# Short GpSimd instructions for the table work, an earlier start on VectorE, and another order of the first transfers

**Trace summary.** How to read it: one execution, slowest core, us unless ns; L and a number is a source line. 1 busy time by engine, 2 the same in 40 slices (tenths; PEclk the granted TensorE clock), 3 DMA queues, 4 the chain that set the end, 5 groups by cost and what they waited for, 6 DMA issues and landing times.

```text
span 697.2 us, 13027 instructions
## 1 busy us (share of the span) xinstructions
PE 621.3 (89%) x4614; PEld 379.4 (54%) x4615; DVE 458.9 (66%) x620; ACT 375.0 (54%) x513; POOL 103.9 (15%) x103
## 2 busy tenths in 40 slices
PE   0789776978988999299999999999999999999996
PEld 0223222324322232167777777777777777777774
DVE  3587749784777886146666666666666666666664
ACT  2589976967767786034444444444444444444442
POOL 2990099960200000000000000000000000000000
PEclk9999979999999999779999999999999999999998
DMA  5598958886899997848999999999999999999982
GB/s 132 189 266 274 313 161 232 255 261 198 232 308 312 308 324 256 313 166 273 298 293 311 301 298 293 308 303 299 300 295 307 300 300 310 297 302 293 311 213 121
DMA packets 64879, 188.73 MB, mean 271 GB/s; under 512 B 10377, under 2 KB 15441, under 8 KB 64849
## 3 DMA queue, kind: packets, MB, share of 16 engines
q1 hardware_dynamic: 64448, 188.25, 85.1%
q10 hardware_dynamic: 400, 0.10, 0.1%
HBM read 118.43 MB, written 67.80 MB: 267 GB/s over the span
## 4 chain that ended last, share of the span: by engine, by line
PE 71%; DMA 10%; DVE 8%; SPq 6%; issue 2%; ACT 2%; DVEq 0%; ACTq 0%
PE psum L983 48%; PE psum L965 8%; PE psum L918 8%; DMA x_scratch<-xt 6%; PE psum L906 6%; DVE xs L764 4%; DVE xt L772 2%; SPq L293 2%; SPq L308 2%; SPq L288 1%; DMA len_i<-in_itok_B_dram 1%; DMA k_bounce<-k_raw 1%; PE psum L928 1%; DMA xt<-in_x_dram 1%; SPq L300 1%
## 5 line engine op out<-in xcount | busy, mean ns | idle before, releaser
L983 PE MATMUL psum<-toep,xs 128*128 128x256 f16 (+3 forms) x2688 | 346.6, 289 | 0.0
L983 PEld LDWEIGHTS psum<-toep,xs 128*128 128x128 f16 x2688 | 247.5, 98 | 88.2 <-issue 2.0
L648 ACT ACTIVATE xs<-psum 128x512 f16<-128x512 f32 x128 | 76.9, 601 | 194.8 <-PE psum L965 194.8
L604 ACT ACTIVATE hid<-psum,bias_all 128x1024 f32<-128x1024 f32 x128 | 135.6, 1109 | 55.6 <-PE psum L908 54.9
L832 DVE SCALAR_TENSOR_TENSOR xs<-psum,xs 128x512 f16<-128x512 f32 x128 | 87.8, 686 | 102.7 <-ACT hid L652 102.7
L918 PE MATMUL psum<-hid,w_sb 128*64 128x512 f32 x512 | 126.4, 612 | 9.3 <-DVE xt L772 4.1
L906 PE MATMUL psum<-xs,w_tab 64*128 64x512 f16 x384 | 98.6, 393 | 34.4 <-DVE xs L764 17.6
L772 DVE SCALAR_TENSOR_TENSOR xt<-psum,b_col,xt 128x1024 f32<-128x1024 f32 x64 | 82.0, 1281 | 69.9 <-PE psum L918 69.9
L764 DVE SCALAR_TENSOR_TENSOR xs<-xt,channel_scale,xs 128x1024 f16<-128x1024 f32 x64 | 107.6, 1683 | 2.0 <-ACT xs L588 2.0
L908 PE MATMUL psum<-xs,w_second 64*128 64x512 f16 x384 | 98.7, 393 | 0.0
L906 PEld LDWEIGHTS psum<-xs,w_tab 64*128 x384 | 32.0, 96 | 119.1 <-issue 90.9
(11 more groups left out here) (109 smaller groups left out, 199.5 us busy)
## 6 DMA issues: line engine op xcount, KB each, us to landing
toep<-k_halves SPq DMA_DIRECT2D x64, 768.0 KB, 7.3
xt<-in_x_dram SPq DMA_DIRECT2D x64, 512.0 KB, 5.2
x_scratch<-xt SPq DMA_DIRECT2D x128, 256.0 KB, 4.0
xt<-x_scratch SPq DMA_DIRECT2D x64, 512.0 KB, 5.7
out_dram<-xt SPq DMA_DIRECT2D x64, 512.0 KB, 3.8
w_second<-w_tab SPq DMA_DIRECT2D x64, 32.0 KB, 4.6
ws_raw<-in_L_cond_W_sess_dram SPq DMA_DIRECT2D x1, 256.0 KB, 8.0
k_bounce<-k_raw SPq DMA_DIRECT2D x1, 256.0 KB, 5.3
```

Of the source, the lines that this page charges most:

```text
L604: nc.scalar.activation(hid[:, s % 2, j, :], flat(hid_banks(s, j)), ACT.Gelu, bias=bias_all[:, bass.ds(2 * p + j, 1)], scale=UNSCALE).then_ ...
L648: nc.scalar.activation(u_hi[:, s % 2, q * (NB // 2):(q + 1) * (NB // 2), :].rearrange("p k b -> p (k b)"), turn_bank(q), ACT.Copy, scale=S ...
L983: ins = M(out_cols, stationary[u], table(half, begin, begin + width), start=start and n == 0, stop=stop and n == 2)
```

**Timings so far.**

| what | value |
|---|---|
| median of 3 runs | 694.65 us (694.43 to 696.57) |
| profiled execution, its time | 699.32 us |
| its span in the trace | 697.2 us |
| TensorE busy | 621.3 us (89%) |
| VectorE busy | 458.9 us (66%) |
| ScalarE busy | 375.0 us (54%) |
| GpSimd busy | 103.9 us (15%) |
| mean granted TensorE clock | 0.975 |
| HBM rate over the span | 267 GB/s |

**Task.**

```python
# first layer
xm  = x * (arange(64) < channel_counts[:, None])[:, :, None]
h   = gelu(einsum('bct,bch->bht', xm, W_sess[session_ids]) + b_sess[session_ids][:, :, None])
out = einsum('bht,hs->bst', h, W2) + b2[None, :, None]
x   = x + out * (arange(T) < seq_lens[:, None])[:, None, :]
# second layer: K is 64 channels x 1024 times
dtA = (-exp(log_A_real) + 1j * A_imag) * exp(log_dt)[:, None]
Ct  = C * (exp(dtA) - 1) / A
K   = 2 * einsum('hn,hnl->hl', Ct, exp(dtA[:, :, None] * arange(1024))).real
y   = causal_convolution(x, K) + x * D[:, None]        # by FFT in the reference
x   = x + y * (arange(T) < length[:, None])[:, None, :]
```

**Modification.** Three things are changed. GpSimd's operations on the tables of 1536 columns are issued as four of 384, those on the products of 2048 columns as eight of 256 (the same elements, in the same order of operations). VectorE makes the low halves of the first two pairs before it reads the shortest length, and converts the lengths later. The first transfers are reordered: the weights `ws_raw` go first on ScalarE's queue, the loads of x directly behind two of the small loads on SyncE's, and the two tensors of lengths after them, with a semaphore of their own.

```diff
-            for ap, src in ((sid_i, session_ids), (cnt_i, channel_counts), (seq_i, seq_lens)):
+            for ap, src in ((cnt_i, channel_counts), (sid_i, session_ids)):
                 sp.dma_start(ap[:], src.partition_broadcast(P)).then_inc(s_ids, 16)
-            sp.dma_start(len_i[:], conv_lens.rearrange("(b a) -> b a", a=1)).then_inc(s_ids, 16)
...
-            sp.dma_start(ws_raw[:], W_sess.rearrange("s c d -> c s d")).then_inc(s_wraw, 16)
             load_x(0, 0)
             load_x(1, 1)
+            sp.dma_start(seq_i[:], seq_lens.partition_broadcast(P)).then_inc(s_lens, 16)
+            sp.dma_start(len_i[:], conv_lens.rearrange("(b a) -> b a", a=1)).then_inc(s_lens, 16)
...
+            def in_quarters(op, *operands):
+                for q in range(4):
+                    ins = op(*(v[:, q * (H // 4):(q + 1) * (H // 4)] for v in operands))
+                return ins
...
-            link(mul(tab_c[:], tab_c[:], tab_c[:]))
-            mul(tab_im[:], tab_im[:], tab_re[:])
+            link(in_quarters(mul, tab_c, tab_c, tab_c))
+            in_quarters(mul, tab_im, tab_im, tab_re)
...
-                mul(split(dst), spread_low(u), spread_high(tab_c))
-                link(mul(split(outer[:]), spread_low(v), spread_high(tab_im)))
-                return add(dst, dst, outer[:])
+                for hs in eighths:
+                    mul(split(dst, hs), spread_low(u, hs), spread_high(tab_c, hs))
+                    ins = mul(split(outer, hs), spread_low(v, hs), spread_high(tab_im, hs))
+                link(ins)
+                for hs in eighths:
+                    ins = add(dst[:, hs], dst[:, hs], outer[:, hs])
+                return ins
...
         def _(act):
+            act.dma_start(ws_raw[:], W_sess.rearrange("s c d -> c s d")).then_inc(s_wraw, 16)
             act.dma_start(bs_sb[:], b_sess).then_inc(s_bs, 16)
...
-            dve.wait_ge(s_ids, 64)
+            dve.wait_ge(s_ids, 32)
...
             def stage1(masked):
-                dve.wait_ge(s_small, 64)
-                for s in range(AHEAD):
-                    split_lo(0, s)
...
+            for s in range(AHEAD):
+                split_lo(0, s)
+            dve.wait_ge(s_small, 64)
             shortest = dve.value_load(seq_min_i[0:1, 0:1])
```

More of the change, by code:

```diff
@@ L162, in build_cond_residual @@
         s_ids = sem("s_ids")
+        s_lens = sem("s_lens")
         s_par = sem("s_par")
@@ L477, in over_times @@
                 return (v.unsqueeze(2).to_broadcast([P, H, TIMES]), times[:].unsqueeze(1).to_broadcast([P, H, TIMES]))
[L479 to L485, removed]
@@ L486, in _ @@
-            link(add(tab_im[:], tab_im[:], tab_k[:]))
-            nc.gpsimd.tensor_scalar(tab_im[:], tab_im[:], PI_BELOW, -PI_BELOW, ALU.min, ALU.max).then_inc(s_tables, 1)
+            def in_quarters(op, *operands):
+                for q in range(4):
+                    ins = op(*(v[:, q * (H // 4):(q + 1) * (H // 4)] for v in operands))
+                return ins
+            in_quarters(mul, tab_re, *over_times(sm("re")))
+            link(in_quarters(mul, tab_im, *over_times(sm("im"))))
@@ new lines, in _ @@
+            link(in_quarters(lambda o, a: line(o, a, 1.0 / (2.0 * math.pi), MAGIC), tab_k, tab_im))
+            link(in_quarters(lambda o, a: nc.gpsimd.tensor_scalar(o, a, -MAGIC, -TWO_PI_PARTS[0], ALU.add, ALU.mult), tab_k, tab_k))
+            link(in_quarters(add, tab_im, tab_im, tab_k))
+            link(in_quarters(lambda o, a: nc.gpsimd.tensor_scalar(o, a, TWO_PI_PARTS[1] / TWO_PI_PARTS[0], 1.0,
+                                                                  ALU.mult, ALU.mult), tab_k, tab_k))
@@ L490, in _ @@
+            link(in_quarters(add, tab_im, tab_im, tab_k))
+            in_quarters(lambda o, a: nc.gpsimd.tensor_scalar(o, a, PI_BELOW, -PI_BELOW, ALU.min, ALU.max),
+                        tab_im, tab_im).then_inc(s_tables, 1)
             pool.wait_ge(s_trig, 6)
-            link(mul(tab_c[:], tab_c[:], tab_c[:]))
-            mul(tab_im[:], tab_im[:], tab_re[:])
-            link(line(tab_c[:], tab_c[:], -2.0, 1.0))
-            link(mul(tab_c[:], tab_c[:], tab_re[:]))
+            link(in_quarters(mul, tab_c, tab_c, tab_c))
@@ L499, in _ @@
+            in_quarters(mul, tab_im, tab_im, tab_re)
+            link(in_quarters(lambda o, a: line(o, a, -2.0, 1.0), tab_c, tab_c))
+            link(in_quarters(mul, tab_c, tab_c, tab_re))
             b_low, b_high, a_low, a_high = (slice(0, LOW), slice(LOW, LOW + HIGH), slice(LOW + HIGH, 2 * LOW + HIGH),
@@ L503, in over_high @@
             def over_high(dst, high):
[L504 to L507, removed]
-                mul(split(dst), spread_low(u), spread_high(tab_c))
-                link(mul(split(outer[:]), spread_low(v), spread_high(tab_im)))
-                return add(dst, dst, outer[:])
+                shape = [P, H // 8, HIGH, LOW]
+                eighths = [slice(q * (H // 8), (q + 1) * (H // 8)) for q in range(8)]
+                spread_low = lambda t, hs: t[:, hs].unsqueeze(2).to_broadcast(shape)
+                spread_high = lambda t, hs: t[:, hs, high].unsqueeze(3).to_broadcast(shape)
+                split = lambda t, hs: t[:, hs].rearrange("p h (x y) -> p h x y", y=LOW)
+                for hs in eighths:
[5 more added lines that the diff above has]
+                return ins
             scaled(u, tab_c[:, :, b_low], is_top[:, 0:1])
@@ L696, in _ @@
             V.tensor_copy(sid_f[:], sid_i[:])
-            V.tensor_copy(len_f[:], len_i[:])
-            V.tensor_copy(seq_f[:], seq_i[:])
             link(V.tensor_copy(cnt_f[:], cnt_i[:]))
@@ L708, in _ @@
                             ALU.mult).then_inc(s_offset, 1)
+            V.tensor_scalar(is_bottom[:], part_index[:], float(N), None, ALU.is_ge)
+            V.tensor_scalar(is_top[:], part_index[:], float(N), None, ALU.is_lt)
+            dve.wait_ge(s_wraw, 16)
+            link(V.tensor_scalar(w_tab[:, :, 0, :], ws_raw[:], SCALE, None, ALU.mult))
+            V.scalar_tensor_tensor(out=w_tab[:, :, 1, :], in0=ws_raw[:], scalar=SCALE, in1=w_tab[:, :, 0, :],
+                                   op0=ALU.mult, op1=ALU.subtract).then_inc(s_wsplit, 1)
+            dve.wait_ge(s_par, 64)
+            c_parts = par[:, 2 * N:4 * N].rearrange("h (n z) -> h n z", z=2)
+            for k, v in enumerate((par[:, 0:N], par[:, N:2 * N], c_parts[:, :, 0], c_parts[:, :, 1])):
+                ins = V.tensor_copy(par2[:, k], v.unsqueeze(1).to_broadcast([H, 2, N]))
+            ins.then_inc(s_par2, 1)
+            dve.wait_ge(s_lens, 32)
+            V.tensor_copy(len_f[:], len_i[:])
+            link(V.tensor_copy(seq_f[:], seq_i[:]))
             for j in range(2):
@@ L713, in _ @@
             link(V.tensor_copy(seq_min_i[:], seq_min[:, 0:1]))
[L714 to L728, removed]
             dve.wait_ge(s_biasmm, 1)
```

**Estimate beforehand.** The prediction took stage 1 to be bound by TensorE waiting for GpSimd's gmat, and behind it by SyncE and DMA as before. Its terms summed as 694.65 - 3 - 3 + 4, about 692.5 us, range 685 to 698.5.

**After the run.** The kernel now needs 0.62% more time.

The changed kernel took 698.72 us (median of 7 runs, 696.94 to 704.23) and the kernel before, run beside it, 694.85 us (7 runs). The ratio is 1.0062, with a 95% interval of 1.0035 to 1.0089: slower by 4.3 us (2.4 to 6.2). The forecast was 692.5 us, and faster.

A forecast was written before the change was run, and what follows sets the result against it.

The forecast's parts named there:

- The start: Before the first low half: earlier weights and x, no 6.3 us lengths wait, 2.03 us off the path; 3 us less.
- the second weights' copy: At the start of stage 1: claimed to become the limit once weights and x land earlier; no size of its own.
- The angle tables: Stage 1, 28 to 48 us: low halves wait about 0.5 us, VectorE fits in 3.41 us; 3 us less.
- The stretch behind the sines: Stage 1, 88 to 158 us: gmat takes GpSimd 73 us, TensorE waits for it, stage about 4 us longer.
- The sum: Whole kernel: 694.65 - 3 - 3 + 4, about 692.5 us.
- The other side: Stage 1: gmat 10 us late, later DMA-bound pairs swallow the start's gain, about 699 us; slower by over 0.3%: chance 0.21.

The follow-up runs named there:

- second comparison: The changed kernel, unchanged, timed once more (12 runs) beside 23 runs of the kernel before: 697.86 us against 696.39, ratio 1.0035 (1.0016 to 1.0054).

**Why the prediction was wrong.**

**The main cause.** The division of GpSimd's table operations behind the sines made the kernel slower. With only that part undone the changed kernel took 690.86 us, 0.9927 of before, instead of 1.0035 to 1.0062. That is a loss of 7.5 to 9.4 us, where the prediction had one of 4. GpSimd resumes its work when ScalarE has made the sines, and from there it needs 74.4 us instead of 63.3 to its last table, gmat. TensorE needs gmat for the kernel products, which it does in the middle of stage 1, between the products of two pairs. It is no longer held by VectorE's low halves (the low part of x in f16, made once for each pair), comes to the kernel products 56.9 us after that resumption instead of 69.5, and stands there for 17.6 us.

**The start.** The prediction took 3 us off for earlier transfers and for two low halves made ahead of reading the shortest length. The size is right: with the start changed alone the kernel took 693.75 us, 3.1 us less than before. In the traces the add of pair 0 starts at 22.6 to 24.8 us with the new start (five traces, mean 24.1) and at 25.1 to 28.0 with the old (three, mean 26.8). Two of the reasons given for it are not. VectorE's first wait is still there, now 6.4 us for the transfer of the session numbers (`sid_i`) instead of the lengths, and its first instruction behind it starts at 7.31 us, against 8.44 and 6.94 in the two traces of before. Nor is the second weights' copy the limit: what TensorE's first product waits for is the first low half, which starts at 13.48 us, against 16.60 and 15.93 before. Of this gain 2.0 us are the idle time that VectorE had directly ahead of it in both traces of before, which the prediction had named and which is gone; the rest is that VectorE's work up to it ends earlier.

**The angle tables.** It took 3 us off for the low halves that no longer wait behind long GpSimd operations up to 48 us. Right within half a microsecond: from pair 0 to pair 16 the trace has 64.9 us instead of 68.4, and GpSimd, now done with them at 63 us instead of 53, still idles 16.9 us before the sines. With the new start and this division alone the kernel took 5.1 us less than before, where the two terms promised 6.

**The stretch behind the sines.** The prediction had gmat ready 73 us after GpSimd's resumption, TensorE waiting for it, and the stage about 4 us longer. This is the step that failed, by its size. From pair 16 to pair 31 the stage is 6.8 us longer, 73.5 us against 66.7. The mechanism was as forecast. VectorE's waits went and the 14 pairs up to pair 30 took 47.8 us instead of 60.0, 12.2 us sooner (12 were forecast); and all of that and more was given back in one wait. What was too small:
- GpSimd took 74.4 us, not 73. The undisturbed gmat part shows the price of an instruction: 154.24 - 139.25 = 15.0 us in 24 parts. Undivided it took 151.69 - 137.78 = 13.9 us in 3, of which 2.2 were two low halves of VectorE (they ended at 142.61 and 147.31 us, GpSimd's operations in front of them at 141.53 and 146.23), so 11.7 without them. 21 more instructions cost 3.3 us, 0.16 each, not 0.14; for the 54 behind the sines that is 8.5 us instead of 7.6, and 74.4 - 51.3 - 8.5 = 14.6 are left for the low halves, near the 14 forecast (15 of them start in this time, where 13 did before and were forecast).
- The idle stretch has its own price: the first 64 kernel products ran at a granted clock of 0.53 and took 3.62 us instead of 2.18, 1.4 us more, where the sum had left half a microsecond for it.
- GpSimd's resumption comes 0.3 us later against pair 16 than before (7.7 us ahead of its add instead of 8.0), which the sum didn't have. The three together are the 2.7 us or so by which the term was short.

**The sum.** 3 + 3 - 4 was a gain of 2 us, small against the doubt in its terms. With the sizes of the traces it is -2.7 - 3.5 + 6.8, a loss of 0.6 us, and the sign is turned. The two comparisons measured losses of 4.3 us (2.4 to 6.2) and 2.4 us (1.1 to 3.8). The timed runs put the error in the same term: undoing the division behind the sines alone is worth 7.5 to 9.4 us by the ratios, and 7.1 or 7.3 us by the spans (695.5 or 695.7 and 688.4), of which 6.7 lie between pairs 16 and 31. Of each kernel one traced execution lay at the median of its runs, 696.58 us before and 697.82 changed. Their spans, 694.4 and 695.7, differ by 1.3 us, which is inside the interval of the second comparison. The larger loss of the first one isn't seen in any trace, and where its further 3 us lie stays open.

The other side that the prediction named had gmat 10 us late and the pairs behind it swallowing the gain of the start, for about 699 us. Only its first half came: gmat is 11.1 us later after GpSimd's resumption than before, 1.4 later than forecast. The pairs 31 to 63 took 120.1 and 119.4 us against 119.3 and 119.7, and swallowed little or nothing. That the measured time lies so near to 699 us is therefore partly luck.

**Two engines taking turns.** That VectorE's low half and GpSimd block one another, while the add to x doesn't, is in the traces: next to a GpSimd operation of 2048 columns the low half takes up to 4.45 us, alone 1.28; the add, with one input from PSUM, takes 1.26 to 1.28 us at all times in all eight traces. The Trainium skill says in "GPSIMD Engine Reference", section "Key points", that GpSimd shares its SBUF interfaces with VectorE and that they contend where VectorE's instruction has two SBUF inputs; the trace agrees, with these numbers. Short parts shorten VectorE's wait (to nothing or a few tenths of a microsecond in most pairs) and leave GpSimd's as it was: a part takes 1.5 to 1.7 us instead of 0.63 where a low half falls on it, about 1 us more, once for each pair, while more pairs now pass in the same time.

**What the transfers take of a gain.** The prediction held that stage 1 would go on behind the products as before. It did: pairs 31 to 63 took 120.1 us, against 119.3 and 119.7. With the kernel products done five pairs later and nothing else altered, the wait for gmat shrank to 5.5 us and the kernel took 687.53 us, 1.5% less than before. So most of the lead at pair 30 (17 to 21 us, by which traces are compared) could be had, and it was the place of the products in TensorE's order that turned it into a wait. The transfers behind took under 1 us of it: pairs 37 to 63 took 96.5 us, against 95.6 and 96.1 before.

**What to carry to other kernels.**

Where two engines take turns, dividing the one's work can speed up the other and slow down the divided one. Here it did so by 8.5 us for the 54 further instructions, and by 2.6 us because the faster partner came by more often, with 15 low halves instead of 13. Look who waits for the divided engine's last result, and how much room it has: here there were 35 us before the sines, where the division gave 3.5 us, and 6 us behind them, where it cost 6.8 us in the trace and 7.5 to 9.4 in the timed runs. If an engine becomes early by such a change, move the point at which it needs the slow result, or the gain ends as a wait there.

**What the runs showed of the hardware.**

- The first products of the kernel start every 0.42 us instead of 0.21, in one trace of the unchanged kernel through the second pair (as in five of the other six traces), in the other for the first pair only, though the granted clock of that stretch is shown as 1.00 in both. That, and a transfer of lengths that landed 1.5 us sooner (VectorE's first instruction behind it at 6.94 us instead of 8.44, but its first low half only at 15.93 instead of 16.60), makes 2.9 us between two executions of one kernel before pair 0 is done; from there to pair 63 they agree within 0.3 us. A single trace of each kernel would have given the wrong sign for this change.
- VectorE's wait for a divided GpSimd operation is mostly much shorter than one part: between 92 and 137 us of the changed kernel the low half took 1.28 to 1.41 us in all pairs but two (1.60 and 1.73), where it takes 1.28 alone. The longest next to a divided operation in any trace is 2.05 us. 0.5 us had been forecast for the wait, before the sines.
- Dividing a GpSimd operation of 2048 columns into eight costs 0.16 us for each further instruction: 24 parts took 15.0 us, and the same work in 3 operations 11.7 without VectorE's two low halves.
